# First loads, the first norm's sums on ScalarE, and earlier reads for cross attention in a two-layer gated attention and expert kernel

**Profile.** One profiled execution on the slowest core, in us unless ns is written; L12 is line 12 of the kernel. 1 busy time (PEld: TensorE's weight loads), 2 busy tenths in 40 slices (PEclk: granted clock), 3 DMA queues, 4 the chain that ended last, 5 costly groups with the idle time before them and its releaser, 6 DMA issues.

```text
span 1289.8 us, 24022 instructions
## 1 busy us (share of the span) xinstructions
PE 1145.9 (89%) x7496; PEld 970.2 (75%) x7496; DVE 982.2 (76%) x2217; ACT 641.6 (50%) x1698; POOL 693.5 (54%) x421
## 2 busy tenths in 40 slices
PE   5489875699978999699899999999999999999998
PEld 3256543589857898589788789889888888888886
DVE  2999999999999899998645453535677777777765
ACT  2333331456544565365454546464455555656564
POOL 3889997998978987989440110101033333333311
PEclk9985675799998999799899999999999999999999
DMA  6233431789838897489765355553111111111100
GB/s 228 90 106 132 139 122 65 223 290 277 264 107 265 271 284 215 161 251 286 245 206 187 115 175 170 177 169 101 32 34 34 34 34 34 33 34 34 33 9 17
DMA packets 134252, 183.20 MB, mean 142 GB/s; under 512 B 11056, under 2 KB 68592, under 8 KB 134128
## 3 DMA queue, kind: packets, MB, share of 16 engines
q1 hardware_dynamic: 129008, 169.10, 41.9%
q0 software_dynamic: 5120, 12.59, 2.9%
HBM read 145.99 MB, written 35.65 MB: 141 GB/s over the span
## 4 chain that ended last, share of the span: by engine, by line
PE 58%; DVE 26%; issue 7%; POOL 5%; ACT 3%; DMA 1%; SPq 0%; DVEq 0%; POOLq 0%; ACTq 0%
PE ZB L1367 7%; PE YB L1381 6%; DVE q_sb L975 6%; PE YD L1422 5%; DVE s L950 4%; PE ZD L1333 4%; PE ZD L1335 4%; PE ZD L1334 4%; PE YB L1422 3%; PE MC L1329 2%; PE ZB L1333 2%; PE ZB L1335 2%; PE ZB L1334 2%; PE MA L1329 2%; POOL prod L625 2%
## 5 line engine op out<-in xcount | busy, mean ns | idle before, releaser
L735 ACT ACTIVATE hid<-ZB,w2b 128x128 f32<-128x128 f32 x768 | 214.8, 377 | 160.1 <-PE YB L1381 82.4
L613 POOL TENSOR_TENSOR prod<-q_sb,kv_sb 128x2048 f32<-128x2048 f32 x48 | 216.4, 4509 | 54.2 <-DVE q_sb L975 34.2
L625 POOL TENSOR_TENSOR prod<-s,kv_sb 128x2048 f32<-128x2048 f32 x48 | 215.5, 4511 | 7.9 <-DVE q_sb L975 7.8
L1367 PE MATMUL ZB<-bt,w1b 128*128 128x128 f32 x1536 | 211.8, 283 | 6.9 <-ACT hid L735 6.1
L601 POOL TENSOR_TENSOR rstd<-ve,neghalf 128x4 f32<-128x4 f32 x64 | 65.7, 1027 | 264.7 <-DVE ve L904 264.4
L1367 PEld LDWEIGHTS ZB<-bt,w1b 128*128 128x128 f32 x1536 | 195.3, 199 | 9.7 <-issue 9.1
L657 POOL TENSOR_TENSOR own_prod<-own_prod,prod 128x512 f32<-128x512 f32 x44 | 56.4, 1281 | 209.0 <-ACT prod L767 208.8
L1179 DVE TENSOR_TENSOR prod<-own_prod,ZD 128x512 f32<-128x512 f32 x102 | 69.9, 685 | 99.6 <-ACT own_prod L757 76.9
L1381 PE MATMUL YB<-w2b,hid 128*128 128x128 f32 x1024 | 143.2, 284 | 0.0
L1381 PEld LDWEIGHTS YB<-w2b,hid 128*128 128x128 f32 x1024 | 130.8, 197 | 13.8 <-ACT hid L735 8.6
L757 ACT ACTIVATE own_prod<-ZD 128x512 f32<-128x512 f32 x102 | 61.1, 599 | 108.7 <-PE ZD L1335 107.1
(11 more groups left out here) (268 smaller groups left out, 2452.8 us busy)
## 6 DMA issues: line engine op xcount, KB each, us to landing
w2b<-in_w SPq DMA_DIRECT2D x96, 516.0 KB
w1b<-in_w SPq DMA_DIRECT2D x96, 512.0 KB
xb<-xs SPq DMA_DIRECT2D x96, 128.0 KB
ctx_t<-in_ctx SPq DMA_DIRECT2D x24, 256.0 KB, 2.7
x2d<-x2s SPq DMA_DIRECT2D x48, 128.0 KB
x<-in_x SPq DMA_DIRECT2D x16, 256.0 KB
xs<-zrow SPq DMA_DIRECT2D x4, 1024.0 KB, 10.7
xrow<-in_x SPq DMA_DIRECT2D x16, 256.0 KB, 3.9
```

The lines of the kernel that those rows point to most:

```text
L613: pool.tensor_tensor(out=prod[:, t % 2, :].rearrange("p (h e d) -> p h e d", h=HEADS, e=HEADS), in0=q.unsqueeze(2).broadcast_to([P, HEADS, ...
L625: pool.tensor_tensor(out=prod[:, (t + 1) % 2, :].rearrange("p (h d e) -> p h d e", h=HEADS, e=HEADS), in0=s0[:, t, :, :].unsqueeze(2).broa ...
L735: act.activation(hid[n % 2][:, j, k * RT:(k + 1) * RT], ZB[j // 2][:, at:at + RT], ACT.Relu, bias=w2b[t % 3][:, k, e, FJ * D + j:FJ * D + ...
L1367: last = pe.matmul(ZB[j // 2][:, at:at + RT], w1b[t % 2][:, k, e, j * P:(j + 1) * P], bt[t % 2][:, k * RT:(k + 1) * RT], start=True, stop= ...
```

**Starting point.**

| what | value |
|---|---|
| median of 3 runs | 1292.67 us (1292.2 to 1294.85) |
| profiled execution, its own time | 1291.83 us |
| its span | 1289.8 us |
| PE busy | 1145.9 us (89%) |
| DVE (VectorE) busy | 982.2 us (76%) |
| POOL (GpSimd) busy | 693.5 us (54%) |
| ACT (ScalarE) busy | 641.6 us (50%) |
| chain that ended last | PE 58%, DVE 26%, issue 7%, POOL 5%, ACT 3%, DMA 1% |

**Computes.**

```
x = x + tanh(g_xattn[0]) * L0_xattn(norm(x), ctx)   # per token: 16 heads x 16 heads, width 8, softmax
x = x + tanh(g_ffn[0])   * L0_ffn(norm(x))          # 2 of 8 experts, picked by trunc(xn[0] + xn[1]) mod 8
x = x + tanh(g_xattn[1]) * L1_xattn(norm(x), ctx)   # per sequence of 64: scores, softmax, two value paths
x = x + tanh(g_ffn[1])   * L1_ffn(norm(x))          # 2 shared units and 8 experts, top 2, silu(a) * b

norm(x) = (x - mean(x)) / sqrt(var(x) + 1e-5)       # over the 128 elements of a token
```

**Modification.** The first loads are put in another order and w_small is loaded in two parts; the four zero stores of 1 MB each go to halves 24, 28, 32 and 36. VectorE does the first chunk's statistics at once; most of its constants come at half 16, and ScalarE's weights at half 14. For the first chunk the banks are used in the order kv0, xt0, q, kv1. For the later 15 chunks the first norm's sums and sums of squares come from ScalarE, at the half 12 of the chunk before and at half 0, with two small operations on VectorE. The pick of an expert compares once with 34 thresholds where it compared twice with 17. Cross attention's gathers come two ticks earlier, its statistics and the power one tick earlier.

```diff
-    _ready = max(h for h, (b, _) in PLACE.items() if b == BLOCK_OF[_c]) // 2 + 5
+    _ready = max(h for h, (b, _) in PLACE.items() if b == BLOCK_OF[_c]) // 2 + 7
@@ tail_uses: order of the banks for the first chunk
+    if s == -1:
+        return {3: [(1, "kv0", 0)], 5: [(0, "xt0", 0)], 7: [(0, "q", 0)], 8: [(1, "kv1", 0)]}.get(k, [])
@@ loads
+            sp.dma_start(x0[:], x_v[0]).then_inc(ld_x.sem, 16)
+            sp.dma_start(bias_raw[:], bias_rows[0:BG].unsqueeze(0)).then_inc(s_bias, 16)
+            sp.dma_start(ctx_t[:], ctx_in[:, 0:CH]).then_inc(ld_ca.sem, 16)
+            sp.dma_start(ws[:, 0:WO], w_small[:, 0:WO]).then_inc(s_ws, 16)
             sp.dma_start(gates_raw[:, 0:2], g_x.partition_broadcast(P)).then_inc(s_g, 16)
             sp.dma_start(gates_raw[:, 2:4], g_f.partition_broadcast(P)).then_inc(s_g, 16)
-            sp.dma_start(x0[:], x_v[0]).then_inc(ld_x.sem, 16)
-            sp.dma_start(ctx_t[:], ctx_in[:, 0:CH]).then_inc(ld_ca.sem, 16)
-            sp.dma_start(ws[:], w_small).then_inc(s_ws, 16)
+            sp.wait_ge(s_ws, 16)
+            sp.dma_start(ws[:, WO:WSMALL], w_small[:, WO:WSMALL]).then_inc(s_ws, 16)
...
-            for b in range(len(BLOCKS)):
-                sp.dma_start(xs[b][8 * GT * RT:ROWS].rearrange("(k p) d -> p k d", p=P),
-                             zrow[:].unsqueeze(1).broadcast_to([P, SPARE, 2 * D])).then_inc(st_zero.sem, 16)
+                if 24 <= half < 24 + 4 * len(BLOCKS) and half % 4 == 0:
+                    sp.dma_start(xs[half // 4 - 6][8 * GT * RT:ROWS].rearrange("(k p) d -> p k d", p=P),
+                                 zrow[:].unsqueeze(1).broadcast_to([P, SPARE, 2 * D])).then_inc(st_zero.sem, 16)
@@ GpSimd
-                        if kc == -1:
+                        if kc == -2:
                             norm(2, c)
...
-                        if kc == -4:
+                        if kc == -6:
                             gather(c, (0, 1))
-                        if kc == -3:
+                        if kc == -5:
                             gather(c, (2, 3))
@@ ScalarE
+            def sums_of_rows(c):
+                if has(c - 1):
+                    act.wait_ge(ln_stats[0].sem, ln_stats[0].at(c - 1))
+                act.wait_ge(ld_x.sem, ld_x.at(c))
+                for j in range(TILES):
+                    last = act.activation(spill[:, j, :], x0[:, j, :], ACT.Copy, accum_out=sums0[:, 0, j:j + 1])
+                last.then_inc(sums0_s.sem, 1)
+
+            def sums_of_squares(c):
+                act.wait_ge(ln_stats[0].sem, ln_stats[0].at(c, 1))
+                for j in range(TILES):
+                    last = act.activation(spill[:, j, :], x0[:, j, :], ACT.Square, bias=nmean[:, 0, j:j + 1], accum_out=sums0[:, 1, j:j + 1])
+                last.then_inc(sums0_s.sem, 1)
...
+                if k == 12 and has(p + 1):
+                    sums_of_rows(p + 1)
+                if k == 0 and has(p) and p > 0:
+                    sums_of_squares(p)
@@ VectorE
+                dve.wait_ge(ld_x.sem, ld_x.at(0))
+                norm_stats(0, lambda j: x0[:, j, :], 0)
...
+            def means_of_rows(c):
+                if c == 1:
+                    dve.wait_ge(s_dve0, 2)
+                dve.wait_ge(sums0_s.sem, sums0_s.at(c - 1, 1))
+                dve.wait_ge(ln_rstd[0].sem, ln_rstd[0].at(c - 1))
+                dve.tensor_tensor(out=nmean[:, 0, :], in0=sums0[:, 0, :], in1=sm("mean"), op=ALU.mult).then_inc(ln_stats[0].sem, 1)
+
+            def variances_of_rows(c):
+                dve.wait_ge(sums0_s.sem, sums0_s.at(c - 1))
+                dve.scalar_tensor_tensor(out=ve[:, 0, :], in0=sums0[:, 1, :], scalar=1.0 / D, in1=sm("eps"), op0=ALU.mult, op1=ALU.add).then_inc(ln_stats[0].sem, 2)
...
-                dve.tensor_tensor(out=hge[:], in0=hs, in1=th_, op=ALU.is_ge).then_inc(s, 1)
-                dve.scalar_tensor_tensor(out=hle, in0=hs, scalar=-1.0, in1=th_, op0=ALU.mult, op1=ALU.is_ge).then_inc(s, 1)
-                dve.wait_ge(pick.sem, pick.at(r, 3))
-                dve.tensor_tensor(out=hge[:], in0=hge[:], in1=hle, op=ALU.subtract).then_inc(s, 1)
+                dve.tensor_tensor(out=hge[:], in0=hs, in1=th_, op=ALU.is_gt).then_inc(s, 1)
...
-                    if has(p):
-                        dve.wait_ge(ld_x.sem, ld_x.at(p))
-                        norm_stats(0, lambda j: x0[:, j, :], p)
+                    if has(p) and p > 0:
+                        variances_of_rows(p)
...
+                if k == 14 and has(p + 1):
+                    means_of_rows(p + 1)
...
-                        if kc == -2:
+                        if kc == 2:
+                            biased(BVV, vv_sb, "vv", c)
+                        if kc == -3:
                             for j in range(TILES):
                                 dve.wait_ge(ld_x2[j].sem, ld_x2[j].at(c))
                             norm_stats(2, lambda j: x2[c % 2][:, j, :], c)
-                        if kc == 2:
-                            biased(BVV, vv_sb, "vv", c)
@@ TensorE, before its first half
-            pe.wait_ge(s_rows, 16)
-            pe.wait_ge(s_dve0, DVE_CONSTS)
-            pe.wait_ge(s_w2u, 16)
+            pe.wait_ge(s_dve0, 3)
```

More of the change, by code:

```diff
@@ L113, in c_parts @@
 def c_parts(tick):
-    return [(c, tick - C0[c]) for c in range(NC) if -4 <= tick - C0[c] < 8]
+    return [(c, tick - C0[c]) for c in range(NC) if -6 <= tick - C0[c] < 8]
 def d_parts(tick):
@@ L223 @@
 SM = {}
-for _name, _n in (("kv", 2 * D), ("mv", 2 * 8), ("mx", 32), ("rec", 32), ("hsum", 4), ("hle", 68), ("htr", 4),
-                  ("slot", 4 * max(BLOCKS)), ("nt", 8), ("end", 8), ("gap", 8), ("skipped", 8), ("h", max(NT)), ("u", max(NT))):
+for _name, _n in (("kv", 2 * D), ("mv", 2 * 8), ("mx", 32), ("rec", 32), ("hsum", 4), ("htr", 4),
+                  ("slot", 4 * max(BLOCKS)), ("nt", 8), ("end", 8), ("mean", 4), ("eps", 4), ("gap", 8), ("skipped", 8), ("h", max(NT)), ("u", max(NT))):
     SM[_name] = slice(_at, _at + _n)
@@ L258, in build @@
         ident, upper, ones = sb("ident", [P, P]), sb("upper", [P, P]), sb("ones", [P, P])
-        thr_i, thr = sb("thr_i", [P, TRUNC_MAX], I32), sb("thr", [P, TRUNC_MAX])
+        thr_i, thr = sb("thr_i", [P, 2 * TRUNC_MAX], I32), sb("thr", [P, 2 * TRUNC_MAX])
         mod_i, modv = sb("mod_i", [P, E0, MOD_K], I32), sb("modv", [P, E0, MOD_K])
@@ L266, in build @@
         neghalf = sb("neghalf", [P, TILES])
+        bias_raw = sb("bias_raw", [1, BG])
         ones_r, bias_hi, bias_lo = sb("ones_r", [1, P], F32R), sb("bias_hi", [1, BG], F32R), sb("bias_lo", [1, BG], F32R)
@@ L280, in build @@
         xrow = [sb(f"xrow{i}", [P, TILES, 2 * D]) for i in range(2)]
-        hge = sb("hge", [P, TILES, TRUNC_MAX])
+        hge = sb("hge", [P, TILES, 2 * TRUNC_MAX])
         heq = sb("heq", [P, TILES, E0, MOD_K])
@@ L331, in build @@
         rank = sb("rank", [P, TILES, E1])
+        sums0, spill = sb("sums0", [P, 2, TILES]), x2[1]
         stats, mv23 = sb("stats", [P, 4, TILES, 6]), sb("mv23", [P, 2, TILES, 2])
@@ L349, in build @@
         mx0, rec0 = sm("mx"), sm("rec")
-        hle = sm("hle").rearrange("p (t n) -> p t n", t=TILES)
         slot_f = sm("slot").rearrange("p (c t) -> p c t", t=TILES)
@@ L356, in tiles @@
             return b[:, :].rearrange("p (j d) -> p j d", j=TILES)
-        s_ws, s_rows, s_cols, s_g, s_w2u = (sem(f"s_{n}") for n in ("ws", "rows", "cols", "g", "w2u"))
+        s_bias, s_ws, s_rows, s_cols, s_g, s_w2u = (sem(f"s_{n}") for n in ("bias", "ws", "rows", "cols", "g", "w2u"))
         s_pool, s_act0, s_dve0 = sem("s_pool_consts"), sem("s_act_consts"), sem("s_dve_consts")
@@ L368, in build @@
         ln_rstd = [signal(f"ln_rstd{k}", 2) for k in range(4)]
+        sums0_s = signal("sums0_ready", 2)
         ln_done = [signal(f"ln_done{k}") for k in range(4)]
@@ L376, in build @@
         av_sum, o_ready = signal("av_sum", TILES), signal("o_ready", 2)
-        pick = signal("expert_pick", 8)
+        pick = signal("expert_pick", 6)
         run_s = signal("run_start")
@@ L427, in conv_piece @@
             return w13[:, ns], w13_hi[:, ns], w13_lo[:, ns]
-        POOL_CONSTS, DVE_CONSTS = 21, 8
+        POOL_CONSTS, DVE_CONSTS = 22, 11
         @block.sync
@@ L492, in _ @@
                 p, a, r = s + 1, s, s - 1
-                if k == 7 and has(p + 1):
+                if k == (7 if p > 0 else 10) and has(p + 1):
                     filled(sp, "kv1", p)
@@ L588, in consts @@
                                    pattern=[[1, E0], [-1, E0]], channel_multiplier=0).then_inc(s_pool, 1)
-                pool.iota(thr_i[:], pattern=[[1, TRUNC_MAX]], base=1, channel_multiplier=0).then_inc(s_pool, 1)
-                pool.iota(mod_i[:], pattern=[[1, E0], [E0, MOD_K]], base=-2 * E0, channel_multiplier=0).then_inc(s_pool, 1)
+                pool.iota(thr_i[:, 0:TRUNC_MAX], pattern=[[1, TRUNC_MAX]], base=1, channel_multiplier=0).then_inc(s_pool, 1)
```

(64 more changed lines are left out.)

**Estimate beforehand.** VectorE was taken to limit the attention stage, TensorE the last stretches. The start's 8 us, attention's 14 and the hand-over's 3 summed to 25 us, 1292.7 to 1268 us, with a range of 1256 to 1281.

**Outcome.** The kernel now needs 0.6% less time.

The changed kernel takes 1285.38 us (median of 13 runs, 1277.8 to 1291.69 us but for one disturbed run of 1471.22 us, which the ratio leaves out). The kernel before, run beside it, takes 1292.69 us (1291.39 to 1294.85). The ratio is 0.994, with a 95% interval of 0.9921 to 0.9958: 7 us less, where 25 were forecast. The changed kernel also spreads by 14 us, the one before by 3.5.

A forecast was written before the change was run, and what follows sets the result against it.

The forecast's parts named there:

- The start: Start of attention: GpSimd's first product, at 24.30 us before, was to come near 16.5 us; about 8 us gained.
- VectorE as the one limit of the attention stage: Attention, 15 of 16 chunks: moved statistics and shorter pick save VectorE about 1.4 us each, 21 us; two thirds counted, 14.
- The six chunks ahead of the experts: Early attention chunks, not forecast apart: among the 15 chunks given about 1.4 us of VectorE savings each.
- ScalarE's room: Attention stage: ScalarE, busy 98 to 104 us of stretches of 180 and 190 us, was to take the sums.
- The strongest way to a slower time: Attention: late x makes ScalarE hold back exponentials and relus, 3 us in 15 chunks, 45 lost, about 1313 us; slower 0.05.
- The hand-over: Into cross attention: two ticks more lead remove VectorE's 5.56 us wait for the first gather; 3 us gained after GpSimd's cost.
- The last stretches: End of the kernel: TensorE is the limit, statistics one tick ahead fill a VectorE wait; nothing counted.

**Why the prediction was wrong.**

The kernel is faster, as forecast, but by 7 us (1292.69 to 1285.38 us) and not by 25, and outside the range of 1256 to 1281. The main cause: from about 250 us on, the chunks of attention have experts beside them, and there the sums that went to ScalarE stand ahead of copies and relus for which TensorE waits, some of them waiting themselves, for x or for a mean from VectorE. In chunks with experts all through, TensorE is full, so VectorE's relief can't shorten them, and the sums make them longer: such a chunk went from 37.81 to 38.80 us with the change, and back to 37.81 with the first norm's statistics put back on VectorE. In the two chunks between blocks of experts TensorE had room and VectorE next to none, but the relief was lost to the same order: they took 36.60 and 35.07 us before, 36.30 each with the change, and 34.88 and 34.74 with the statistics put back. With ScalarE keeping the sums only for the six chunks ahead of the experts, the kernel took 1279.49 us, ratio 0.9906 to the kernel before (0.9877 to 0.9935), against 0.994 of the full change (0.9921 to 0.9958). The intervals just overlap, so the lengths of the chunks show the cause more firmly than the total times.

Point by point:

- The start, forecast at 8 us. GpSimd's first product came 9.2 us earlier (15.12 for 24.30 us), more than forecast, but VectorE's first own product only 6.2 us earlier. The constants that moved behind the start met GpSimd's product, and one conversion on VectorE stood for 4.40 us. With statistics and reads as they were before, so that only the start and the shorter pick were left, the kernel took 1286.42 us, 5.9 us less than the kernel before, run beside it. The reason held; the size was 2 us too large.
- VectorE as the one limit of the attention stage, forecast at 14 us, with TensorE and GpSimd close behind and ScalarE free to take the sums. This is the step that failed. It was read from two windows of 180 and 190 us in which VectorE was busy 94% and 92% and TensorE 91% and 93%. They mix two kinds of chunk. In chunk 8 TensorE was busy for 37.79 of 37.81 us, and VectorE for 35.08; in the chunk of 376.92 to 413.52 us, between two blocks of experts, TensorE was busy for 25.67 of 36.60, and VectorE for 35.81. No fraction of VectorE's savings can be had in the first kind. In the second there was room for some of it, but ScalarE's squares waited 7.44 us there for a mean that comes late in VectorE's order, with the relus behind them, and then VectorE waited 3.18 us for TensorE. The stage ended level with the kernel before, at 605.49 for 605.83 us. It had come in 6.2 us ahead from the start, so it lost 5.9 us where a gain of 14 was forecast. The kernel with only cross attention's reads and statistics put back has the same code up to there, and its profile lost 2.5. From chunk 7 to chunk 15 that one took 350.06 us, and the kernel with the first norm's statistics put back on VectorE 342.69: the sums on ScalarE cost 7.4 us there, 3.3 of them in the two chunks between blocks.
- The six chunks ahead of the experts, in the same term. There the sums on ScalarE did bring 3.8 us (251.14 us at chunk 6, for 254.90 with the statistics put back; 2.8 by the other profile of the same code, at 252.12), some 0.6 us a chunk and not 1.4. From 68 to 251 us these chunks run at a mean granted clock of 0.54 to 0.75, and of the chain that ended last in the kernel before, about half goes through VectorE there, a quarter through TensorE and a sixth through GpSimd. Which of these took the rest wasn't tried.
- ScalarE's room, read from 98 to 104 us busy in those windows, 55%. The strongest way to a slower time had it that ScalarE would hold back the relus, but only if x came late. It did hold them back, and x was only a part of it. TensorE's wait for relus went from 2.2 to 7.3 us: 4.8 in three chunks where the sums waited for x (6.8 us in all, where 45 were priced over 15 chunks), 1.7 in the two between blocks, where the squares waited for the mean, and 0.8 in two where nothing was late and the sums alone stood in the way. With the sums made twice the kernel took 1.0102 times as long as the one before. With the sums behind the relus of their half a chunk with experts all through took 38.45 us, and one between blocks 35.01. The busy share says nothing of how soon one instruction must follow another.
- The hand-over, forecast at 3 us. The wait of 5.56 us for the first gather is gone, and the way from the last chunk of attention to the first x3 product (the result of cross attention) fell from 52.80 to 47.39 us, 5.4 us in the profile. With the reads and their statistics put back alone the kernel took 1288.28 us, 3 us more than the changed kernel, with intervals that just overlap. This term held, within what the runs can tell.
- The last stretches, forecast at nothing: 0.9 us from the first x3 to the end. This held.

In the two profiles the parts add up to the fall of the span, 6.6 us: 6.2 at the start, 5.9 lost in the attention stage, 5.4 at the hand-over, 0.9 in the rest.

What stays open: the changed kernel's profile also shows chunk 7 at 43.11 us, with a granted clock of 0.92, where two other kernels with the sums on ScalarE have 38.74 and 38.95 at 1.00. So some 4 us of that execution go with the fall of the clock. The granted clock is 0.60 from 266 to 274 us, right behind a wait of TensorE of 1.42 us for relus; in the kernel with cross attention's reads put back the wait there is 0.68 us and the clock stays at 1.00. But behind the wait of 2.23 us in chunk 13 it stays at 1.00 too. Why it fell there and not in the others wasn't tried; this and the stall of the last section may be what spreads the runs over 14 us.

**What to carry to other kernels.**

Look for the limit in windows of one repeat of the schedule, not in the mean of a stage: an engine at 37.79 of 37.81 us in one chunk and at 25.67 of 36.60 in another comes out as 91% beside another of 94%. A chain that goes through one engine doesn't say that the engine beside it has room. When work moves to an engine with a low busy share, look at what it has to wait for, what stands behind it in that engine's order and who waits for that; 3 us of sums cost 1 us of a TensorE-bound chunk, and 1.4 to 1.7 us of one in which VectorE had next to no idle time. And where a change brings gains in one kind of chunk and losses in another, bind it to the first kind, or put the new work behind what others wait for.

**What the runs showed of the hardware.**

A tiny VectorE operation can take as long as GpSimd's product beside it. In the kernel with ScalarE's sums for chunks 1 to 6 alone, the timeline of the hand-over has:

```profile
598.62 8.96 POOL L634 TENSOR_TENSOR prod<-s,kv_sb 128x2048 f32<-128x2048 f32 x2
...
603.08 4.53 DVE L943 TENSOR_SCALAR nmean<-mv 128x4 f32<-128x4 f32 x1
...
611.73 0.61 PE L1518 MATMUL MA<-oh_all,upper 128*128 128x32 f32 x2 [5.75 <-DVE oh_all L1072]
```

Four elements per partition take 4.53 us and end at 607.61, where GpSimd's two products end (607.58); TensorE then waits 5.75 us for VectorE's next results. Behind that wait eight matmuls of YB took 2.08 us, where eight took 1.06 ahead of it, at a mean granted clock of 0.63 from 611.73 to 622.00 us. The conversion of the thresholds (19.68 to 24.08 us) ends with GpSimd's product of 15.12 to 24.05 in the same way. In the changed kernel the same line shows both sides (duration in ns: least, median, most):

```profile
L943 DVE TENSOR_SCALAR nmean<-mv x32: 169/170/441, 614.1 to 1245.3; 128x4 f32<-128x4 f32 x32
L943 DVE TENSOR_SCALAR nmean<-YD x17: 160/161/163, 5.0 to 642.9; 128x4 f32<-128x4 f32 x17
```

The form that reads a PSUM bank (YD) never took over 163 ns, though in the kernel before 14 of its 32 ran beside a GpSimd product. The form that reads the mv tile in SBUF is the one that stalls: 4.53 us above, and a median of 834 ns in the kernel before:

```profile
L903 DVE TENSOR_SCALAR nmean<-mv x32: 170/834/1142, 624.2 to 1251.8; 128x4 f32<-128x4 f32 x32
```

Of these 32, 18 started beside a GpSimd product of 1.28 us and took 0.83 to 1.14 us, each ending within 0.05 us of that product; the other 14 took 0.17. The first of them:

```profile
965.59 1.28 POOL L657 TENSOR_TENSOR own_prod<-own_prod,prod 128x512 f32<-128x512 f32 x1
...
965.91 1.00 DVE L903 TENSOR_SCALAR nmean<-mv 128x4 f32<-128x4 f32 x1
```

The Trainium skill, page "SBUF — State Buffer", section "Who interferes with whom", states it as a lock: a copy, cast or tensor_scalar of VectorE in a two-port mode and a GpSimd instruction exclude each other for the whole of the one that came first. The ends that coincide here agree with it; in which mode these operations ran, no trace here shows.
